# Four score banks and two shared banks for maxima, fills and shift rows in a layer-1 attention

### What does this kernel compute?

```python
def _L1_xattn_ref(x, context, Wq, Wk, Wv, Wo, bo):
    h, dh = 16, 64
    q = (x @ Wq).reshape(B, Nq, h, dh)
    k = (context @ Wk).reshape(B, Nk, h, dh)
    v = (context @ Wv).reshape(B, Nk, h, dh)
    scores = jnp.einsum('bqhd,bkhd->bhqk', q, k) * scale
    attn = jax.nn.softmax(scores, axis=-1)
    out = jnp.einsum('bhqk,bkhd->bqhd', attn, v).reshape(B, Nq, h * dh)
    return out @ Wo + bo

x = x + tanh(g_xattn[0]) * L0_xattn(layernorm(x), ctx)
x = x + tanh(g_ffn[0])   * L0_ffn(layernorm(x))
x = x + tanh(g_xattn[1]) * _L1_xattn_ref(layernorm(x), ctx, ...)
x = x + tanh(g_ffn[1])   * L1_ffn(layernorm(x))
```

### Which lines change?

Scores take four banks (0, 1, 2 and 7). Bank 7 is no longer there for fills and shift rows, which take turns with the maxima in banks 5 and 6, by one list of 27 entries to a pass in TensorE's order: each entry takes the bank of the entry two places before it and waits for whoever reads that one (a reduction, a fill's copy or a row's move). The second exponential is written back into the score bank in all split units, not in the first six alone, so a score matmul waits for the low part of the unit four before it. The second half's shift row is issued at unit 6 and no longer at unit 7. Two counters of an early stage become one, and one wait for a load, long done, is added ahead of the layer-0 output.

```diff
+    SCORE = (0, 1, 2, 7)
-    SHIFT_AT = (19, 7)
+    SHIFT_AT = (19, 6)
-    IN_PSUM = range(6)
+    IN_PSUM = range(24)
 def whole_c(u):
-    return ps[0:KP, u % 3, 0:HQ] if u in IN_PSUM else P[u % 4][:, :]
+    return ps[0:KP, SCORE[u % 4], 0:HQ] if u in IN_PSUM else P[u % 4][:, :]
+shared = []
+for u in range(UN):
+    if u + UN in MAX_AT:
+        shared.append(("max", MAX_AT.index(u + UN), 0))
+    elif u in MAX_AT:
+        shared.append(("max", MAX_AT.index(u), 1))
+    if u in SHIFT_AT:
+        shared.append(("row", SHIFT_AT.index(u), 1 - SHIFT_AT.index(u)))
+    if u in FILL_AT:
+        shared.append(("fill", FILL_AT.index(u), 1))
+def shared_bank(kind, n, k):
+    i = place(kind, n)
+    return 5 + (i + (1 - k if shared[i][2] else k)) % 2
+def bank_free(eng, kind, n, b, last=False):
+    i = place(kind, n)
+    cycle = b - shared[i][2]
+    while True:
+        i -= 2
...
+        if what == "max":
+            eng.wait_ge(s["redC"], MU * owner + m + 1)
+        elif what == "fill":
+            eng.wait_ge(s["fevC"], 4 * owner + m + 1)
+        else:
+            eng.wait_ge(s["rowC"], 2 * owner + m + 1)
+        return
 def fill_c(b, q, k, bank=None):
-    wait(eng, s["fevC"], 4 * b + q)
+    bank = shared_bank("fill", q, k)
+    bank_free(eng, "fill", q, b)
 def maximum(b, k, n, last=False):
-    wait(eng, s["redC"], MU * b + n - 1)
-    eng.matmul(ps[0:QT, 5 + (n + k) % 2, 0:KC], ...)
+    bank_free(eng, "max", n, b, last)
+    eng.matmul(ps[0:QT, shared_bank("max", n, k), 0:KC], ...)
 def shift_c(b, h, k, last=False):
     eng.wait_ge(s["negC"], g + 1)
-    eng.wait_ge(s["fevC"], filled)
+    bank_free(eng, "row", h, b, last)
 def qk(b, k, u):
-    w = (u - 3) % UN
-    if w in IN_PSUM and w not in FULL:
-        eng.wait_ge(s["ploC"], NS * b + split_units(w) + 1)
-    else:
-        wait(eng, s["expC"], UN * b + u - 2)
-    eng.matmul(ps[:, u % 3, 0:HQ], ...)
+    w = (u - 4) % UN
+    if not isinstance(b, int) or b > 0 or u >= 4:
+        if w in IN_PSUM and w not in FULL:
+            eng.wait_ge(s["ploC"], NS * (b if u >= 4 else b - 1) + split_units(w) + 1)
+        else:
+            eng.wait_ge(s["expC"], UN * b + u - 3)
+    eng.matmul(ps[:, SCORE[u % 4], 0:HQ], ...)
```

More of the change, by code:

```diff
@@ L254, in flamingo_two_layer_kernel @@
         names = """x_in w_in wq_in row_in w1_in k_in w2_in w3_in ident const prep_pe prep_ev prep_misc gates
-            xt_pe xt_ev xs_st xs_d xs_v xs_rs xs_rc xs_x xn_pe turn_pe turn_ev mh_pe mh_ev mh_hi mh_lo nh_pe nh_ev convert
+            xt_pe xt_ev xs_d xs_v xs_rs xs_rc xs_x xn_pe turn_pe turn_ev mh_pe mh_ev mh_hi mh_lo nh_pe nh_ev convert
             ln_mean ln_xc ln_sq ln_var ln_ve ln_rs ln_bc ln_xn
@@ L309, in whole_c, with place @@
         def whole_c(u):
-            return ps[0:KP, u % 3, 0:HQ] if u in IN_PSUM else P[u % 4][:, :]
+            return ps[0:KP, SCORE[u % 4], 0:HQ] if u in IN_PSUM else P[u % 4][:, :]
         def split_units(u):
             return u - sum(f < u for f in FULL)
+        shared = []
[8 more added lines that the diff above has]
+                shared.append(("fill", FILL_AT.index(u), 1))
+        assert len(shared) % 2 == 1
+        def place(kind, n):
+            return [(e[0], e[1]) for e in shared].index((kind, n))
+        def shared_bank(kind, n, k):
[6 more added lines that the diff above has]
+                i -= 2
+                if i < 0:
+                    i, cycle, last = i + len(shared), cycle - 1, False
+                    if isinstance(cycle, int) and cycle < -1:
+                        return
+                what, m, ahead = shared[i]
+                if isinstance(cycle, int) and cycle == -1 and (what == "fill" or not ahead):
+                    continue
+                if last and ahead:
+                    continue
+                owner = cycle + ahead
+                if what == "max":
[4 more added lines that the diff above has]
+                    eng.wait_ge(s["rowC"], 2 * owner + m + 1)
+                return
         def later(b, n):
@@ L653, in _, with fill_evac_c @@
             stage_a_items(eng, body_a)
-            def fill_evac_c(q, k):
+            def fill_evac_c(q, k, bank):
                 T = T_hi if q < 2 else T_lo
-                src = bank16(7, fp16)[0:C1, 0:6 * 128].rearrange("p (j k) -> p j k", j=6)
+                src = bank16(bank, fp16)[0:C1, 0:6 * 128].rearrange("p (j k) -> p j k", j=6)
                 eng.activation(T[k][0:C1, 6 * (q % 2):6 * (q % 2) + 6, 0:KP], src[:, :, 0:KP], ACT.Copy)\
@@ L668, in _ @@
                 eng.wait_ge(s["fillC"], q + 1)
-                fill_evac_c(q, 0)
+                fill_evac_c(q, 0, 7)
             for g in range(G):
@@ L723, in body_c @@
                     if u in FULL:
-                        eng.activation(P[slot][:, :], ps[0:KP, u % 3, 0:HQ], ACT.Exp).then_inc(s["expC"], 1)
+                        eng.activation(P[slot][:, :], ps[0:KP, SCORE[u % 4], 0:HQ], ACT.Exp).then_inc(s["expC"], 1)
                     else:
-                        eng.activation(P_hi[slot][:, :], ps[0:KP, u % 3, 0:HQ], ACT.Exp).then_inc(s["exhC"], 1)
-                        eng.activation(whole_c(u), ps[0:KP, u % 3, 0:HQ], ACT.Exp,
+                        eng.activation(P_hi[slot][:, :], ps[0:KP, SCORE[u % 4], 0:HQ], ACT.Exp).then_inc(s["exhC"], 1)
+                        eng.activation(whole_c(u), ps[0:KP, SCORE[u % 4], 0:HQ], ACT.Exp,
                                        bias=math.log(WHOLE)).then_inc(s["expC"], 1)
@@ L735, in body_c @@
                         eng.wait_ge(s["fillC"], 4 * (b + 1) + q + 1)
-                        fill_evac_c(q, 1 - k)
+                        fill_evac_c(q, 1 - k, shared_bank("fill", q, 1 - k))
             body_c(0, 0, True, False)
@@ L792, in _ @@
             for t in range(14):
-                eng.bn_stats(stx[:, t, :], xnat[:, t, :]).then_inc(s["xs_st"], 1)
-            eng.wait_ge(s["xs_st"], 14)
+                eng.bn_stats(stx[:, t, :], xnat[:, t, :]).then_inc(s["xs_d"], 1)
+            eng.wait_ge(s["xs_d"], 14)
             eng.tensor_tensor(smx[:, 0, :], stx[:, :, 1], stx[:, :, 4], ALU.subtract).then_inc(s["xs_d"], 1)
             eng.tensor_tensor(smx[:, 1, :], stx[:, :, 2], stx[:, :, 5], ALU.add).then_inc(s["xs_d"], 1)
-            eng.wait_ge(s["xs_d"], 2)
+            eng.wait_ge(s["xs_d"], 16)
             eng.scalar_tensor_tensor(smx[:, 0, :], smx[:, 0, :], 0.25 * (1.0 + EPS), smx[:, 0, :], ALU.mult, ALU.mult)\
@@ L801, in _ @@
                .then_inc(s["xs_d"], 1)
-            eng.wait_ge(s["xs_d"], 4)
+            eng.wait_ge(s["xs_d"], 18)
             eng.tensor_tensor(smx[:, 2, :], smx[:, 0, :], smx[:, 1, :], ALU.add).then_inc(s["xs_v"], 1)
@@ L1026, in maximum @@
                 eng.wait_ge(s["maxC"], MU * b + n + 1)
-                eng.tensor_reduce(mx[:, t, c:c + 1], ps[0:QT, 5 + (n + k) % 2, 0:KC], AX.X, ALU.max)\
+                eng.tensor_reduce(mx[:, t, c:c + 1], ps[0:QT, shared_bank("max", n, k), 0:KC], AX.X, ALU.max)\
                    .then_inc(s["redC"], 1)
@@ L1033, in maximum, with row_c @@
                     eng.tensor_reduce(mneg[:, ts], mx[:, ts, :], AX.X, ALU.max, negate=True).then_inc(s["negC"], 1)
-            def row_c(b, h):
+            def row_c(b, h, k):
                 eng.wait_ge(s["mtC"], 2 * b + h + 1)
-                eng.tensor_scalar(AU16[C:C1, b, hi_at[h]:hi_at[h] + HQ], bank16(7, fp16)[0:1, HQ * h:HQ * h + HQ],
+                eng.tensor_scalar(AU16[C:C1, b, hi_at[h]:hi_at[h] + HQ], bank16(shared_bank("row", h, k), fp16)[0:1, HQ * h:HQ * h + HQ],
                                   WHOLE / SPLIT / ONE_HI, None, ALU.mult).then_inc(s["rowC"], 1)
@@ L1048, in body_c @@
                     if u == ROW_AT[1]:
-                        row_c(b, 1)
+                        row_c(b, 1, k)
                     if u == ROW_AT[0] and not last:
-                        row_c(b + 1, 0)
+                        row_c(b + 1, 0, 1 - k)
                     if last and u - INVERT_AT in range(NREC):
@@ L1061, in _ @@
                 if n == MU0 - 1:
-                    row_c(0, 0)
+                    row_c(0, 0, 0)
             body_c(0, 0, False)
@@ L1386, in _, with fill_c @@
             stage_a_items(eng, body_a)
-            def fill_c(b, q, k):
+            def fill_c(b, q, k, bank=None):
                 eng.wait_ge(s["natC_hi" if q < 2 else "natC_lo"], 2 * b + q % 2 + 1)
-                wait(eng, s["fevC"], 4 * b + q)
-                src, dst = (nat_hi if q < 2 else nat_lo)[k], bank16(7, fp16)
+                if bank is None:
+                    bank = shared_bank("fill", q, k)
+                    bank_free(eng, "fill", q, b)
+                else:
+                    wait(eng, s["fevC"], 4 * b + q)
+                src, dst = (nat_hi if q < 2 else nat_lo)[k], bank16(bank, fp16)
                 for i in range(6):
@@ L1405, in _ @@
             for q in range(4):
-                fill_c(0, q, 0)
+                fill_c(0, q, 0, 7)
```

(37 more changed lines are left out.)

### What does the profiler show before the change?

One profiled execution on the slowest core, in us unless ns is written; L12 is line 12 of the kernel. 1 busy time (PEld: TensorE's weight loads), 2 busy tenths in 40 slices (PEclk: granted clock), 3 DMA queues, 4 the chain that ended last, 5 costly groups with the idle time before them and its releaser, 6 DMA issues.

```text
span 1540.7 us, 31431 instructions
## 1 busy us (share of the span) xinstructions
PE 1390.5 (90%) x8474; PEld 796.4 (52%) x8474; DVE 1299.9 (84%) x2704; ACT 1103.4 (72%) x2238; POOL 385.1 (25%) x296
## 2 busy tenths in 40 slices
PE   5677878889989999999999999999999999897987
PEld 4466656754745554545555455555545554445333
DVE  3799999545889999999999999999999999566884
ACT  2578777534759998999999899998999999001332
POOL 2465565410701212112121111212112120001332
PEclk9678787669979999999999999999999999896999
DMA  9222220000000000000000000000000001000000
GB/s 231 71 77 82 86 75 1 31 1 1 0 31 16 25 22 15 30 15 30 15 17 28 15 30 15 25 20 15 30 15 30 17 0 6 4 0 1 7 6 12
DMA packets 24192, 44.13 MB, mean 29 GB/s; under 512 B 8076, under 2 KB 15820, under 8 KB 24140
## 3 DMA queue, kind: packets, MB, share of 16 engines
q1 hardware_dynamic: 21392, 41.18, 9.3%
q10 hardware_dynamic: 2748, 2.29, 0.6%
HBM read 42.09 MB, written 0.92 MB: 28 GB/s over the span
## 4 chain that ended last, share of the span: by engine, by line
PE 53%; DVE 23%; issue 11%; ACT 8%; DVEq 1%; POOL 1%; DMA 1%; SPq 1%; ACTq 0%; POOLq 0%
DVE mx L1027 7%; PE ps L1513 6%; PE ps L1514 5%; PE ps L1518 5%; PE ps L1491 5%; DVE work L1046 4%; PE ps L1519 4%; PE ps L1585 3%; ACT w L726 3%; DVE mx L866 2%; PE ps L1543 2%; DVE AU L837 2%; PE ps L1322 2%; ACT work L727 2%; PE ps L1394 2%
## 5 line engine op out<-in xcount | busy, mean ns | idle before, releaser
L726 ACT ACTIVATE w<-ps 125x448 f16<-125x448 f32 x704 | 401.9, 571 | 89.5 <-PE ps L1514 82.3
L1027 DVE TENSOR_REDUCE mx<-ps 128x1 f32<-128x500 f32 x672 | 451.8, 673 | 16.7 <-PE ps L1491 13.8
L1046 DVE SCALAR_TENSOR_TENSOR work<-w,work 125x448 f16<-125x448 f16 x512 | 313.4, 617 | 4.3 <-ACT work L727 2.8
L727 ACT ACTIVATE work<-ps 125x448 f32<-125x448 f32 x512 | 299.3, 585 | 0.0
L1513 PE MATMUL ps<-AU,work 97*128 (+1 forms) x768 | 273.1, 356 | 18.5 <-DVE work L1046 18.5
L1514 PE MATMUL ps<-AU,work 97*128 (+1 forms) x768 | 270.3, 352 | 0.0
L1518 PE MATMUL ps<-w,work 125*97 125x448 f16 x704 | 255.4, 363 | 5.6 <-DVE work L1046 5.4
L1491 PE MATMUL ps<-work,AU 96*128 96x500 f16 x672 | 256.3, 382 | 3.3 <-DVE mx L1027 1.7
L1519 PE MATMUL ps<-work 125*97 125x448 f16 x704 | 247.3, 351 | 0.0
L471 POOL TENSOR_TENSOR work<-work,part 125x576 f16<-125x576 f32 x64 | 72.0, 1147 | 699.6 <-PE ps L1519 689.1
L1518 PEld LDWEIGHTS ps<-w,work 125*97 125x97 f16 x704 | 87.3, 124 | 110.1 <-DVE work L1046 57.3
(11 more groups left out here) (259 smaller groups left out, 2406.4 us busy)
## 6 DMA issues: line engine op xcount, KB each, us to landing
work<-in_ctx_dram SPq DMA_DIRECT2D x32, 562.5 KB
AU<-in_ctx_dram SPq DMA_DIRECT2D x24, 504.0 KB
work<-in_ctx_dram SPq DMA_DIRECT2D x8, 504.0 KB
AU<-in_ctx_dram SPq DMA_DIRECT2D x24, 58.5 KB
AU<-in_x_dram SPq DMA_DIRECT2D x1, 896.0 KB, 5.7
out_dram<-work SPq DMA_DIRECT2D x4, 224.0 KB, 2.5
AU<-in_L_xattn_Wq_dram ACTq DMA_DIRECT2D x1, 512.0 KB, 6.6
AU<-in_L_xattn_Wo_dram ACTq DMA_DIRECT2D x1, 512.0 KB, 17.6
```

What stands on the lines that cost most here:

```text
L726: eng.activation(P_hi[slot][:, :], ps[0:KP, u % 3, 0:HQ], ACT.Exp).then_inc(s["exhC"], 1)
L727: eng.activation(whole_c(u), ps[0:KP, u % 3, 0:HQ], ACT.Exp, bias=math.log(WHOLE)).then_inc(s["expC"], 1)
L1027: eng.tensor_reduce(mx[:, t, c:c + 1], ps[0:QT, 5 + (n + k) % 2, 0:KC], AX.X, ALU.max)\
L1046: eng.scalar_tensor_tensor(P_lo[slot][:, :], P_hi[slot][:, :], -SPLIT, whole_c(u), ALU.mult, ALU.add).then_inc(s["ploC"], 1)
```

### What were the times without the change?

| | TensorE | VectorE | ScalarE | GpSimd |
|---|---|---|---|---|
| busy, us | 1390.5 | 1299.9 | 1103.4 | 385.1 |
| share of the span | 90% | 84% | 72% | 25% |

### What did the forecast say?

With three engines nearly full in layer-1 attention, the prediction took VectorE's idle time as all that could be won. 0.58 + 0.45 - 0.5 = 0.53 us a pass, times 32, is 17 us: 1520 us, range 1495 to 1543.

### Did it help?

The edit hardly moved the run time (-0.47%).

The changed kernel takes 1529.8 us, median of 20 executions (1525.15 to 1535.82), where the kernel before takes 1536.8 us in as many. The ratio is 0.9953 with a 95% interval of 0.9939 to 0.9968: faster by 7.0 us, where 17 were forecast.

A forecast was written before the change was run, and what follows sets the result against it.

The forecast's parts named there:

- The stall on a score bank: Layer-1 attention: TensorE's wait for VectorE before a score matmul, 0.58 us a pass, should go with four banks.
- The row issued a unit earlier: VectorE waits 0.90 us a pass for two shift rows; issuing one a unit earlier should take half, 0.45 us.
- The second exponential in PSUM: 546 ns into PSUM against 585 into SBUF: 16 units a pass save 0.62 us of ScalarE, off the path.
- What comes: New waits in the maxima's banks, a fill for a reduction and a maximum for the shift row, lose 0.5 us a pass.
- The strongest other way: Four fills each stall TensorE for half their 0.82 us copy, 1.6 us a pass: about 1555 us; slower given 0.21.
- Only VectorE's idle time: In layer-1 attention only VectorE's idle time, about 1.5 us a pass, can be won, not the ScalarE work.

### Why was the prediction right in its direction and wrong in its size?

The change is worth 7.0 us, where 17 were forecast. It is the sum of four effects, taken one after the other by the ratios of runs that add one part at a time, times 1537 us. The pass lengths are read from the traces, and the last column is what the prediction put for the part:

| part | us | of a pass, us | put at, us |
|---|---|---|---|
| second half's row issued at unit 6, not 7 | -9.8 | -0.30 | -0.45 |
| fills and rows in the banks of the maxima | +13.8 | +0.37 | +0.50 |
| fourth score bank | -17.5 | -0.46 | -0.58 |
| second exponential in PSUM in the other 16 units | +6.3 | +0.12 | 0 |
| sum | -7.2 | -0.27 | -0.53 |

The main cause of the outcome: the fourth bank does what it was forecast to do, and most of that is spent on one new TensorE stall of 0.59 us a pass, at the maximum of unit 20. It waits for the bank of the maximum before it, because the shift row stands between the two in the list of shared banks, and that bank's reduction stands behind the row's move in VectorE's order. With nothing changed but the order of these two on VectorE, the stall is gone and the kernel takes 1510.96 us, 0.9834 of before, with a pass 0.57 us shorter. Without sharing the same exchange gives 0.23 us a pass; the difference of 0.34 is nearly the whole price of sharing. What is left of the gain without that exchange is no more than the earlier row gives alone, in the kernel before: 1529.94 us.

Two terms of the prediction failed. It put the wider use of PSUM at nothing, as a saving of ScalarE off the path; this costs 0.12 us a pass by the traces (0.20 by the ratios, whose intervals just touch). And it took half of VectorE's wait for rows as won in full, 0.45 us, where the earlier row gives 0.30. Together they are 0.27 us by the traces, and 0.26 are missing from the forecast of 0.53. The other two errors cancel: the fourth bank was put 0.12 us too high as a gain, and sharing 0.13 too high as a loss.

- **The stall on a score bank, put at 0.58 us a pass, goes: right, and a little large.** TensorE's score matmul waited 6.4 us for VectorE in 300 us and now waits for nothing. Four banks against three, with all else equal, took the kernel from 1542.29 to 1524.99 us, about 0.46 to 0.55 us in each of 32 passes, by the trace and by the ratio.
- **The row issued a unit earlier, put at 0.45 us: the mechanism is right, the size too large.** Done alone it gave 9.8 us, 0.30 us a pass. VectorE's wait for rows fell from 10.0 to 3.4 us in 300 us, 0.60 us a pass, but only half of that shortened the pass; TensorE's stall of 0.75 us at unit 0 stayed as it was.
- **The second exponential in PSUM, put at a saving of 0.62 us of ScalarE and off the path: wrong in both.** The 546 and 585 ns are record lengths, not the pace. By the starts, an instruction back to back behind an exponential into SBUF comes 0.42 us after it at the least, and behind one into PSUM 0.46 us, so 16 units cost ScalarE about 0.6 us a pass. And ScalarE is on the path once a fill holds a bank of the maxima until ScalarE has copied it. With the 16 units back in SBUF, TensorE's two stalls behind such copies fell from 0.18 to 0.10 and from 0.15 to 0.10 us, and the kernel took 1524.99 us.
- **What comes, put at half of the gain, 0.5 us a pass: near in size by luck, wrong in its waits.** Sharing costs 0.37 us a pass by the trace and 0.43 by the ratios. The prediction named the fill's wait for a reduction and the maximum's wait for a row; at the four fills, and at the maxima of units 8 and 21, which take a row's bank, TensorE's gaps are the usual ones. It did not see that any entry between two maxima makes the second wait for the reduction of the first: 0.59 us at unit 20, where this reduction comes behind the row on VectorE, and 0.18 and 0.13 us behind a fill at units 3 and 14. Moving the row back to unit 7 shows it again: a second stall of 0.58 us, at unit 8, and 1549.81 us.
- **The strongest other way, each fill stalling TensorE for half its 0.82 us copy, didn't come.** The largest stall behind a fill's copy is 0.18 us, at unit 15, for the fill of unit 13. The row at unit 6, behind the fill of unit 4, loses 0.15 us, where a row loses 0.10 in the kernel before, and the maxima behind the fills of units 2 and 10 don't wait for the copy.
- **Only VectorE's idle time, about 1.5 us a pass, can be won: this bound did not set the time.** VectorE's share rose from 47.30 to 48.35 of 50 us, and after the exchange on VectorE to 293.82 of 300 (98%), but the chain of the kernel after is TensorE: it shows 76% of the span.

The Trainium skill ("Perfetto Trace Analysis", Identifying the Most-Contended Engine) says that the busy share of matmuls is no good measure of how near TensorE is to its limit, because matmuls are pipelined. The trace agrees: in the kernel before TensorE showed 48.50 of 50 us busy while a pass held about 1.7 us of stalls out of 27.16, twice what the 1.5 us in 50 would leave.

### What carries over to other kernels?

A ring of buffers that takes turns by position is only as deep as the entries between two of the same kind allow: one odd entry halves the double buffering at that place, and the wait that it makes grows with what the consumer has queued ahead of the release. So when buffers are pooled, go through the order of the consumer engine, not only through that of the producer, and put the release that another engine waits for first. Change one part at a time even within a joint redesign: here one line, the earlier row, was worth the whole, and another line that was not in the change, 18 us. An engine that was off the path can come onto it when its release of a buffer is pooled with others: here the pace of ScalarE.

### What did the runs show of the hardware that had not been expected?

**Where an operand lies can slow two engines at once.** VectorE's subtraction of 125x448 took 0.61 us with one input in PSUM, or with both in SBUF and GpSimd idle, and 0.97 to 1.57 us with both in SBUF when it started while GpSimd ran its own elementwise instructions on SBUF; a pair of those rose from 2.43 to 3.19 us. The kernel with the second exponential in SBUF in all units took 1587.17 us, and 1524.99 us with the six units beside GpSimd in PSUM. The Trainium skill ("SBUF — State Buffer", Who interferes with whom) says that a VectorE instruction with two SBUF inputs contends with a GpSimd instruction that reads SBUF. The trace agrees in both directions.

**A record of ScalarE gets longer without the engine getting slower.** In the kernel before, exponentials back to back:

```profile
792.00 0.62 ACT L726 ACTIVATE w<-ps 125x448 f16<-125x448 f32 x1
...
792.43 0.63 ACT L727 ACTIVATE work<-ps 125x448 f32<-125x448 f32 x1
...
792.85 0.64 ACT L726 ACTIVATE w<-ps 125x448 f16<-125x448 f32 x1
...
793.27 0.65 ACT L727 ACTIVATE work<-ps 125x448 f32<-125x448 f32 x1
```

They start 0.42 to 0.43 us apart and are listed with 0.62 to 0.65. In the kernel after, with the second one in PSUM, a pair listed with 0.55 and 0.56 starts 0.42 us apart too, and only behind the one in PSUM is the next start 0.46 us away:

```profile
805.21 0.55 ACT L772 ACTIVATE w<-ps 125x448 f16<-125x448 f32 x1
...
805.63 0.56 ACT L773 ACTIVATE ps<-ps 125x448 f32<-125x448 f32 x1
...
806.09 0.56 ACT L762 ACTIVATE AU<-ps 97x448 f32 x1
```

From 600 to 900 us of the kernel after, what follows an exponential into PSUM back to back starts 0.46 us after it or later, in all 201 cases; behind one into SBUF in the kernel before the shortest distance is 0.42 us. So the write back into the score bank costs 0.04 us, where the records, 546 ns against 585, show it as the shorter.

With the second exponential in SBUF in all units its mean record was 562 ns, as in PSUM (564), so 585 against 546 in the kernel before told of the units, not of the memory. The Trainium skill ("Perfetto Trace Analysis", DVE / Act Engine Instruction) has the record run on to the acknowledgement of the write, while the next instruction may start its reads before that; the overlap here agrees. What an instruction costs its engine is to be read from the distance of starts.
